# The order of TensorE's work inside an attention step of a four-layer Flamingo block

## The chip, the cores and the metric

The kernel runs on one core of a Trainium2 chip. The core's engines work from queues of their own and wait for each other by semaphores: TensorE (PE, with its weight loads PEld), VectorE (DVE), ScalarE (ACT), GpSimd (POOL) and the sync engine (SP), which issues transfers. The time is device microseconds for one execution. In the profile, L728 is line 728 of the kernel.

## The reference, cut to what matters

Four layers, each a cross-attention (16 heads of 16 dimensions, 8 sequences of 256 tokens) and a feed-forward part. Only the attention is touched. For layer 0 it is

```python
scores = jnp.einsum('bhqd,bhkd->bhqk', q, k) / scale
scores = jnp.where(mask == 0, jnp.asarray(NEG, scores.dtype), scores)   # layer 0 alone
attn = jax.nn.softmax(scores, axis=-1)
out = jnp.einsum('bhqk,bhkd->bhqd', attn, v)
```

and layers 1 to 3 are the same without a mask, with projections before and behind.

## The kernel before

Each layer's attention is 64 steps. A step is one sequence and two heads, and it is worked off in six stages on TensorE, named as the functions in the code:

- `select` (lines 695 to 698): four matmuls with a selection matrix stack the high and low parts of q and k of two heads into bank 0. ScalarE copies the bank to `qk` (line 1200, `sel_done`).
- `scores_nat` (712): four matmuls, queries by keys, into banks 1 and 2, each on half of the array's rows (49 rows from partition 0 or 64). In layer 0 two more matmuls (719) on the whole array add the mask. VectorE takes the negated row maxima, one reduction for each head (1599, `max_done`), into `nm`.
- `max_rows` (728): two 128x128 transposes bring these maxima into bank 6. VectorE adds them to the stack in `qk` (1606, `maxT_done`).
- `scores_key` (739, mask 746 in layer 0): the same scores, keys by queries, the maximum already subtracted, into banks 3 and 4. ScalarE takes the exponentials (1207, `exp_done`) into `probs` or `xng`.
- `times_v` (764), in every second step, for two steps at once: sixteen matmuls on four strips of 32 columns of the array, into bank 5. VectorE copies the result (1612, `pv_done`).
- `back` (778), in every second step: two 128x128 transposes into bank 7, which VectorE divides by the sums (1619, 1622, `o_done`).

The stages form a software pipeline. In turn k TensorE runs `select` of step k, `scores_nat` of k-1, `max_rows` of k-2, `scores_key` of k-3, `times_v` of k-4 and `back` of k-5. The first two sequences are written out and the other six run in a loop of three turns of sixteen steps; a short list of the same stages empties the pipeline. VectorE has its own fixed order in turn k: the two reductions of step k-1, the addition of k-2, the copy of k-4 if that is odd, the division of k-5 if that is odd. ScalarE's is the copy of stack k, then the two exponentials of k-3. Each instruction waits for the semaphores named in the stage. `max_rows` of step n waits until both reductions of n are done and, since bank 6 is single, until the addition of step n-1 has read it. `scores_nat` of n waits for the stack of n and for both reductions of n-1.

Of the kernel before, what the change touches and what calls it, by code (L numbers as in the profile page):

```python
# [88 lines left out]
def build(nc, io, upto=8):  # L89

    ctx = ExitStack()
    with ctx:
# [499 lines left out]
        def _(pe):  # L592
            pe.wait_ge(const_in, 32)

            def transposes(u, g):

                pe.wait_ge(xn_ready, GROUPS * u + g + 1)
                at = xT_bank(u, g)
                same = [n for n in range(g) if xT_bank(u, n) == at]
                if same:  # L600

                    pe.wait_ge(*((x0l_done, same[-1] + 1) if u == 1 else (xT_done, GROUPS * (u - 1) + same[-1] + 1)))
                for c in range(KC):
                    for t in range(4):
                        mm = pe.transpose(PS[:, at + c, t * P:(t + 1) * P],  # L605
                                          xn_slot(u, g)[:, t, c * P:(c + 1) * P], ident[:])
                mm.then_inc(xT_mm, 1)
# [42 lines left out]
            def project(l):  # L650
                if l == 0:
                    for g in range(GROUPS):
                        transposes(0, g)
                    pe.wait_ge(consts, 4)
                    return
                if l == 1:
                    for g in range(GROUPS):
                        if g == GROUPS - 1:
                            transposes(2, 0)
                        keys_values(l, g)  # L660
                    for g in range(GROUPS):
                        queries(l, g)
                else:

                    keys_values(l, 0)
                    keys_values(l, 1)
                    for g in range(GROUPS):
                        if g + 2 < GROUPS:
                            keys_values(l, g + 2)
                        transposes(2 * l, g)  # L670
                        queries(l, g)

            def attend(l, i):

                s0 = STEPS * l + 2 * PAIRS * i
                j0 = QUADS * l + PAIRS * i
                peeled = isinstance(i, int)
                for k in range(2 * PAIRS):
                    for stage, lag in ((select, 0), (scores_nat, 1), (max_rows, 2), (scores_key, 3), (times_v, 4),
                                       (back, 5)):  # L680
                        n = k - lag
                        if n >= 0 or not peeled:
                            stage(l, s0 + n, n % (2 * PAIRS), 2 * i + n // PAIRS, j0 + n // 2)
# [98 lines left out]
            def out_transposes(l, b):  # L782

                b0, p = B * (l - 1) + b, b % 2
                pe.wait_ge(o_done, QUADS * l + QUADS // B * (b + 1))
                if b >= 2:
                    pe.wait_ge(oTr_done, b0 - 1)
                for kc in range(KC):
                    for qt in range(2):
                        mm = pe.transpose(PS[:, p, kc * 256 + qt * P:kc * 256 + (qt + 1) * P],  # L790
                                          onat[:, 2 * b + qt, kc * P:(kc + 1) * P], ident[:])
                mm.then_inc(oTr_mm, 1)

            def out_project(l, b):

                b0, p = B * (l - 1) + b, b % 2
                if b == 0:
                    pe.wait_ge(bo_v, 2 * l)
                pe.wait_ge(oTr_done, b0 + 1)
                if b >= 2:  # L800
                    pe.wait_ge(xo_done[l], b - 1)
                for qt in range(2):
                    o = PS[:, 2 + p, qt * D:(qt + 1) * D]
                    pe.matmul(o, ones_r[:], bo_s[:], start=True, stop=False)
                    for kc in range(KC):
                        mm = pe.matmul(o, oTs[:, p, kc * 256 + qt * P:kc * 256 + (qt + 1) * P], wproj[:, 3, kc, :],  # L806
                                       start=False, stop=(kc == KC - 1))
                mm.then_inc(wo_mm, 1)

            def router(l, g):  # L810

                if g == 0:
                    pe.wait_ge(wg_in, 16 * l)
                else:
                    pe.wait_ge(lg_done[l], g)
                    to_tokens(l, g - 1)
                for kc in range(KC):
                    mm = pe.matmul(PS[0:8, 7, :], wg[:, kc, :], xnT[:, kc, ds(g * 512, 512)],
                                   start=(kc == 0), stop=(kc == KC - 1))
                mm.then_inc(lg_mm[l], 1)  # L820

            def to_tokens(l, g):
                pe.wait_ge(lg_done[l], g + 1)
                if g == 3:
                    pe.wait_ge(route_v[l], 1)
                for t in range(4):
                    mm = pe.transpose(PS[:, 4 + g % 3, 8 * t:8 * t + 8], lgT[:, t * P:(t + 1) * P], ident[0:8, 0:8])
                mm.then_inc(lgn_mm[l], 1)
# [44 lines left out]
            def feed():  # L873

                todo = [(n, j) for n in range(GROUPS) for j in range(NJ[0])]
                pe.wait_ge(w0l_done, 1)
                hidden(*todo[0])
                hidden(*todo[1])
                for at, (n, j) in enumerate(todo):
                    if at + 2 < len(todo):  # L880
                        hidden(*todo[at + 2])
                    outputs(n, j)
# [109 lines left out]
            def to_rows(bank, column):  # L992

                for t in range(4):
                    mm = pe.transpose(PS[:, bank, t * P:(t + 1) * P], column(t).broadcast_to([P, P]), ident[:])
                return mm
# [71 lines left out]
            for l in lo_l:  # L1068
                u = 2 * l
                project(l)  # L1070
                attend(l, 0)
                with pe.Fori(1, B // 2) as i:
                    attend(l, i)

                for k in range(5):
                    for stage, lag in ((scores_nat, 1), (max_rows, 2), (scores_key, 3), (times_v, 4), (back, 5)):
                        n = k - lag
                        if n < 0:
                            stage(l, STEPS * (l + 1) + n, n % (2 * PAIRS), B + n // PAIRS, QUADS * (l + 1) + n // 2)
                if l:  # L1080
                    out_transposes(l, 0)
                    for b in range(B):
                        if b + 1 < B:
                            out_transposes(l, b + 1)
                        if b == 0 and l == 3:

                            pe.wait_ge(o_done, QUADS * (l + 1))
                            pe.wait_ge(q3_v, 1)
                            pe.matmul(PS[:, 7, 0:2], ones[:], q3[:, 0:2], start=True, stop=True).then_inc(q3_mm, 1)
                        out_project(l, b)  # L1090
                if not ffn(l):
                    continue
                u += 1
                if l:
                    pe.wait_ge(xo_done[l], B)

                if l == 3:

                    pe.wait_ge(q3_rows, 1)
                    for g in range(GROUPS):  # L1100
                        to_rows(4 + g, lambda t: s1[:, 4 * g + t:4 * g + t + 1]).then_inc(row_mm, 1)
                transposes(u, 0)
                for g in range(GROUPS):
                    if g + 1 < GROUPS:
                        transposes(u, g + 1)
                    if l in (1, 2):
                        pe.wait_ge(xT_done, GROUPS * 2 * l + g + 1)
                        router(l, g)
                if l in (1, 2):
                    to_tokens(l, GROUPS - 1)  # L1110
                if l == 0:
                    feed()
                elif l < 3:
                    sparse(l)
                else:
                    quantised()
# [1068 lines left out]
```

## Time and profile before

| what | value |
|---|---|
| median of 3 runs (lowest, highest) | 2042.24 us (2040.77, 2047.74) |
| profiled execution, time and span | 2042.09 us, 2040.3 us |
| TensorE busy, 11223 matmuls | 1744.3 us, 85% |
| VectorE busy | 1258.6 us, 62% |
| ScalarE busy | 819.6 us, 40% |
| GpSimd busy | 426.2 us, 21% |
| mean granted TensorE clock | 0.918 of 2.4 GHz |

The share of TensorE says little by itself, as a matmul's duration covers its way through the pipeline and overlaps that of the next one. How long a group of matmuls really holds the engine is the distance between its first start and the first start of the next group. The timeline merges neighbours of one line into a row ("x4"). The idle time in square brackets stands in front of an instruction, with what ended it. The attention stages of the four layers start, by the first `select` of each, at 37.6, 452.2, 1146.7 and 1689.1 us, and the last `select` of each is at 245.4, 611.9, 1310.4 and 1850.6 us.

### The profile page before, as it was taken

The page shows a single profiled execution, that of the slowest core. Times are in us where ns is not written, and L with a number is a line of the kernel's source. Part 1 is how long each engine was busy: PE and PEld are TensorE (multiplying, and loading weights), DVE is VectorE, ACT ScalarE, POOL GpSimd, SP SyncE. Part 2 cuts the span into 40 slices and gives each one's busy share as a digit, 9 for nine tenths or more (in the row PEclk, how much of TensorE's full clock was granted, in tenths as well). Part 3 has the DMA queues.
Part 4 walks back from the last instruction along what each step waited for, and adds up shares of the span by engine and source line. Part 5 has one row for each costly group of instructions (what it writes and reads, how often), then busy time and mean ns, then how long its engine had stood idle before and what let it go on. Part 6 is the DMA issues. An engine that isn't in the chain of part 4 may idle for free.

```text
span 2040.3 us, 34969 instructions
## 1 busy us (share of the span) xinstructions
PE 1744.3 (85%) x11223; PEld 1194.3 (59%) x11224; DVE 1258.6 (62%) x2740; ACT 819.6 (40%) x1442; POOL 426.2 (21%) x283
## 2 busy tenths in 40 slices
PE   3999959989996379998998799954899968999585
PEld 2555548856664157776775466631677735666333
DVE  6666663347785834443426577666355476786787
ACT  3555534426662123332321366611333225664332
POOL 2000120000002473345305100033635140002000
PEclk9999969998998689998998699976999987999888
DMA  5004020010000134221012100002432230000000
GB/s 179 22 22 157 0 65 1 20 64 2 1 0 2 44 110 170 94 72 62 31 47 80 50 2 0 0 12 72 165 122 85 80 103 1 1 0 1 0 11 31
DMA packets 65609, 101.09 MB, mean 50 GB/s; under 512 B 6824, under 2 KB 49998, under 8 KB 65392
## 3 DMA queue, kind: packets, MB, share of 16 engines
q1 hardware_dynamic: 51952, 55.85, 8.4%
q0 software_dynamic: 13568, 44.05, 6.5%
q8 instruction: 56, 0.92, 0.2%
q14 instruction: 33, 0.27, 0.0%
HBM read 69.86 MB, written 30.02 MB: 49 GB/s over the span
## 4 chain that ended last, share of the span: by engine, by line
PE 73%; DVE 11%; POOL 6%; issue 5%; ACT 2%; DMA 1%; SPq 0%; DVEq 0%; POOLq 0%
PE PS L764 6%; PE PS L712 6%; PE PS L739 6%; PE PS L728 4%; PE PS L921 4%; PE PS L944 3%; PE PS L695 3%; PE PS L946 3%; PE PS L945 3%; PE PS L806 3%; PE PS L923 3%; PE PS L922 2%; PE PS L918 2%; POOL xs_sorted L571 2%; PE PS L932 2%
## 5 line engine op out<-in xcount | busy, mean ns | idle before, releaser
L1599 DVE TENSOR_REDUCE nm<-PS 128x2 f32<-128x512 f32 x512 | 329.9, 687 | 121.3 <-PE PS L712 79.8
L1200 ACT ACTIVATE qk<-PS,cols 128x512 fp32r<-128x512 f32 x256 | 176.4, 689 | 111.2 <-PE PS L698 110.7
L1207 ACT ACTIVATE xng<-PS 128x512 f32<-128x512 f32 x256 | 139.0, 595 | 89.7 <-PE PS L739 51.6
L1207 ACT ACTIVATE probs<-PS 128x512 f32<-128x512 f32 x256 | 139.0, 595 | 88.5 <-PE PS L739 49.4
L488 POOL COPY vbuf<-vall 128x512 f32 (+1 forms) x32 | 19.7, 624 | 649.5 <-PE PS L764 622.0
L542 POOL TENSOR_TENSOR whi<-wslot,zero 128x4096 fp32r<-128x4096 f32 (+1 forms) x16 | 84.8, 5303 | 329.9 <-PE PS L946 194.8
L1273 ACT ACTIVATE hn<-PS 128x512 f32<-128x512 f32 x117 | 69.9, 597 | 179.5 <-PE PS L923 179.5
L944 PE MATMUL PS<-whi,hh 128*128 x468 | 141.8, 303 | 0.0
L1278 ACT ACTIVATE hh<-PS 128x512 fp32r<-128x512 f32 x117 | 65.7, 595 | 180.6 <-PE PS L932 180.6
L712 PE MATMUL PS<-qk 49*128 49x256 f32 x1024 | 135.0, 343 | 2.1 <-DVE nm L1599 2.1
L946 PE MATMUL PS<-wlo,hh 128*128 x468 | 133.9, 286 | 0.0
L945 PE MATMUL PS<-whi,hl 128*128 x468 | 133.7, 286 | 0.0
L739 PE MATMUL PS<-qk 49*128 49x256 f32 x1024 | 132.1, 337 | 1.1 <-ACT xng L1207 0.8
L605 PE MATMUL PS<-ident,xng 128*128 128x128 f32 x192 | 34.2, 340 | 106.2 <-DVE xng L1474 81.1
L728 PE MATMUL PS<-ident,nm 128*128 128x128 f32 x512 | 112.0, 302 | 2.1 <-DVE qk L1606 2.1
L695 PE MATMUL PS<-q_hi,sel 128*128 (+1 forms) x256 | 101.4, 396 | 14.0 <-issue 10.7
L544 POOL TENSOR_TENSOR wlo<-wslot,whi 128x4096 fp32r<-128x4096 f32 (+1 forms) x16 | 107.9, 6746 | 1.3
L921 PE MATMUL PS<-whi,xh 128*128 x234 | 106.5, 455 | 0.0
L1606 DVE TENSOR_TENSOR qk<-PS,qk 128x256 fp32r<-128x256 f32 x256 | 106.0, 414 | 0.5 <-PE PS L728 0.5
L739 PEld LDWEIGHTS PS<-qk 49*128 49x128 f32 x1024 | 78.7, 190 | 46.9 <-issue 46.9
L1885 DVE TENSOR_TENSOR hl<-PS,hh 128x512 fp32r<-128x512 f32 x117 | 77.2, 687 | 45.0 <-ACT hh L1278 45.0
L712 PEld LDWEIGHTS PS<-qk 49*128 49x128 f32 x1024 | 80.8, 195 | 40.0 <-issue 7.1
(294 smaller groups left out, 3979.4 us busy)
## 6 DMA issues: line engine op xcount, KB each, us to landing
wslot<-W_dram POOLq DMA_DIRECT2D x16, 1024.0 KB, 8.5
ys_sorted<-yo SPq DMA_DIRECT2D x78, 128.0 KB, 1.7
wide<-ctxT_dram SPq DMA_DIRECT2D x16, 512.0 KB, 5.4
wslot<-W_dram POOLq DMA_DIRECT2D x16, 512.0 KB, 5.8
xg<-xs_sorted SPq DMA_DIRECT2D x62, 128.0 KB, 2.0
xs_sorted<-yo SPq DMA_DIRECT2D x1, 4992.0 KB, 23.9
wproj<-wproj_dram SPq DMA_DIRECT2D x3, 1024.0 KB
wslot<-W_dram SPq DMA_DIRECT2D x2, 1152.0 KB, 9.5
```

The source lines that it names most:

```text
L695: pe.matmul(PS[:, 0, 0:256], sel[:, v, :], q_hi[:, oc, at], start=True, stop=False)
L712: mm = pe.matmul(PS[:, 1 + h, qt * S:(qt + 1) * S], qk[rows, k % 4, qt * P:(qt + 1) * P], qk[rows, k % 4, 256:512], start=(l > 0 or qt == ...
L728: mm = pe.transpose(PS[:, 6, qt * P:(qt + 1) * P], nm[:, k % 2, qt, :], ident[:])
L739: mm = pe.matmul(PS[:, 3 + h, kt * S:(kt + 1) * S], qk[rows, k % 4, 256 + kt * P:256 + (kt + 1) * P], qk[rows, k % 4, 0:256], start=(l > 0 ...
L764: mm = pe.matmul(PS[32 * strip:32 * strip + 32, 5, 0:256], vbuf[:, (k // PAIRS) % 2, kt, (DH + 1) * head:(DH + 1) * head + 32], probs_at(n ...
L921: pe.matmul(PS[:, 1 + h, :], xh[:, p, c, :], hi[:, w], start=False, stop=False)
L944: pe.matmul(o, hh[:, j, :], hi[:, w], start=False, stop=False)
L945: pe.matmul(o, hl[:, j, :], hi[:, w], start=False, stop=False)
L946: mm = pe.matmul(o, hh[:, j, :], lo[:, w], start=False, stop=(j == nj - 1))
L1200: nc.scalar.activation(qk[:, k % 4, :], PS[:, 0, :], ACT.Identity, bias=col("max_row")).then_inc(sel_done, 1)
L1207: nc.scalar.activation(probs_at(k, h), PS[:, 3 + h, :], ACT.Exp, scale=SCALE).then_inc(exp_done, 1)
L1599: nc.vector.tensor_reduce(nm[:, k % 2, :, at:at + 1], PS[:, 1 + h, :].rearrange("p (q n) -> p q n", q=2), AX.X, ALU.max, negate=True).then ...
```

## The change

Both lists of stages, that of the steps and that which empties the pipeline, are written in another order. The lags, the stages, their waits and their data stay, and so does the order of the other engines.

```diff
@@ -676,8 +676,8 @@
                 j0 = QUADS * l + PAIRS * i
                 peeled = isinstance(i, int)
                 for k in range(2 * PAIRS):
-                    for stage, lag in ((select, 0), (scores_nat, 1), (max_rows, 2), (scores_key, 3), (times_v, 4),
-                                       (back, 5)):
+                    for stage, lag in ((select, 0), (max_rows, 2), (back, 5), (scores_nat, 1), (scores_key, 3),
+                                       (times_v, 4)):
                         n = k - lag
                         if n >= 0 or not peeled:
                             stage(l, s0 + n, n % (2 * PAIRS), 2 * i + n // PAIRS, j0 + n // 2)
@@ -1073,7 +1073,7 @@
                     attend(l, i)
 
                 for k in range(5):
-                    for stage, lag in ((scores_nat, 1), (max_rows, 2), (scores_key, 3), (times_v, 4), (back, 5)):
+                    for stage, lag in ((max_rows, 2), (back, 5), (scores_nat, 1), (scores_key, 3), (times_v, 4)):
                         n = k - lag
                         if n < 0:
                             stage(l, STEPS * (l + 1) + n, n % (2 * PAIRS), B + n // PAIRS, QUADS * (l + 1) + n // 2)
```

TensorE in the kernel before, layer 1, from the last matmul of a selection to the start of the next; the semaphores that an instruction waits for are in brackets:

```order
L698 MATMUL PS<-k_lo,sel 128x256
L712 MATMUL PS<-qk 128x256 [waits max_done,sel_done]
L712 MATMUL PS<-qk 128x256 x3
L728 MATMUL PS<-ident,nm 128x128 [waits maxT_done,max_done]
L728 MATMUL PS<-ident,nm 128x128
L739 MATMUL PS<-qk 128x256 [waits exp_done,maxT_done]
L739 MATMUL PS<-qk 128x256 x3
L778 MATMUL PS<-ident,pvs 128x128 [waits o_done,pv_done]
L778 MATMUL PS<-ident,pvs 128x128
L695 MATMUL PS<-q_hi,sel 128x256 [waits sel_done]
```

And in the changed kernel, at the same place:

```order
L698 MATMUL PS<-k_lo,sel 128x256
L728 MATMUL PS<-ident,nm 128x128 [waits maxT_done,max_done]
L728 MATMUL PS<-ident,nm 128x128
L778 MATMUL PS<-ident,pvs 128x128 [waits o_done,pv_done]
L778 MATMUL PS<-ident,pvs 128x128
L712 MATMUL PS<-qk 128x256 [waits max_done,sel_done]
L712 MATMUL PS<-qk 128x256 x3
L739 MATMUL PS<-qk 128x256 [waits exp_done,maxT_done]
L739 MATMUL PS<-qk 128x256 x3
L695 MATMUL PS<-q_hi,sel 128x256 [waits sel_done]
```

The transposes of the maxima (728) and of the output (778) now both stand in front of the scores (712), and the two kinds of scores (712, 739) follow each other directly. The waits are the same; those of 728 and 778 now stand in front of the scores of step k-1 in the queue.

TensorE in layer 0, where the mask's matmuls (719, 746) belong to the scores, before:

```order
L698 MATMUL PS<-k_lo,sel 128x256
L712 MATMUL PS<-qk 128x256 [waits max_done,sel_done]
L712 MATMUL PS<-qk 128x256 x3
L719 MATMUL PS<-wslot,bar 128x512 x2
L728 MATMUL PS<-ident,nm 128x128 [waits maxT_done,max_done]
L728 MATMUL PS<-ident,nm 128x128
L739 MATMUL PS<-qk 128x256 [waits exp_done,maxT_done]
L739 MATMUL PS<-qk 128x256 x3
L746 MATMUL PS<-wslot,bar 128x512 x2
L778 MATMUL PS<-ident,pvs 128x128 [waits o_done,pv_done]
L778 MATMUL PS<-ident,pvs 128x128
L695 MATMUL PS<-q_hi,sel 128x256 [waits sel_done]
```

And in the changed kernel:

```order
L698 MATMUL PS<-k_lo,sel 128x256
L728 MATMUL PS<-ident,nm 128x128 [waits maxT_done,max_done]
L728 MATMUL PS<-ident,nm 128x128
L778 MATMUL PS<-ident,pvs 128x128 [waits o_done,pv_done]
L778 MATMUL PS<-ident,pvs 128x128
L712 MATMUL PS<-qk 128x256 [waits max_done,sel_done]
L712 MATMUL PS<-qk 128x256 x3
L719 MATMUL PS<-wslot,bar 128x512 x2
L739 MATMUL PS<-qk 128x256 [waits exp_done,maxT_done]
L739 MATMUL PS<-qk 128x256 x3
L746 MATMUL PS<-wslot,bar 128x512 x2
L695 MATMUL PS<-q_hi,sel 128x256 [waits sel_done]
```

Here too 728 and 778 have moved in front of 712. Each group of scores still has its mask behind it.

VectorE in layer 1, two turns, the same in both kernels:

```order
L1599 TENSOR_REDUCE nm<-PS 128x2 [waits maxT_mm,nat_mm]
L1599 TENSOR_REDUCE nm<-PS 128x2 [waits nat_mm]
L1606 TENSOR_TENSOR qk<-PS,qk 128x256 [waits maxT_mm]
L1612 COPY pvs<-PS 128x256 [waits oT_mm,pv_mm]
L1599 TENSOR_REDUCE nm<-PS 128x2 [waits maxT_mm,nat_mm]
L1599 TENSOR_REDUCE nm<-PS 128x2 [waits nat_mm]
L1606 TENSOR_TENSOR qk<-PS,qk 128x256 [waits maxT_mm]
L1619 RECIPROCAL rc<-PS 128x8 [waits oT_mm]
L1622 TENSOR_TENSOR wide<-PS,rc 128x2x64 [waits rc_done]
```

The addition (1606) of a step stands behind the two reductions (1599) of the step after it, and the copy (1612) behind that addition.

## Rows read from the trace of the kernel before

**Rows 1.** The page, shares of the chain of work that ended last.

```profile
PE 73%; DVE 11%; POOL 6%; issue 5%; ACT 2%; DMA 1%; SPq 0%; DVEq 0%; POOLq 0%
```

**Rows 2.** Busy time by window: PE, PEld, DVE, ACT, POOL, granted clock, DMA, GB/s.

```profile
495.00:605.00 110.00, 110.00 (x1017) 71.80 (x1014) 87.74 (x200) 75.81 (x133) 3.09 (x5) 1.00 0.00 1
...
88.00:242.00 154.00, 154.00 (x1254) 90.93 (x1251) 105.95 (x229) 79.61 (x140) 10.35 (x9) 1.00 0.19 63
1157.00:1170.00 13.00, 13.00 (x67) 8.38 (x66) 5.78 (x12) 6.41 (x12) 0.00 (x0) 0.50 0.00 0
1980.00:1990.00 10.00, 8.58 (x24) 3.21 (x22) 10.00 (x13) 5.93 (x7) 0.00 (x0) 1.00 0.15 52
1990.00:2000.00 10.00, 6.22 (x19) 3.26 (x19) 7.71 (x10) 2.03 (x3) 0.00 (x0) 0.83 0.00 0
```

**Rows 3.** Timeline, layer 1: start us, us, engine, line, operation; TensorE.

```profile
505.10 0.39 PE L695 MATMUL PS<-q_hi,sel 128*128 x1
...
505.57 0.28 PE L698 MATMUL PS<-k_lo,sel 128*128 x1
505.77 0.51 PE L712 MATMUL PS<-qk 49*128 49x256 f32 x4
506.21 0.44 PE L728 MATMUL PS<-ident,nm 128*128 128x128 f32 x2
506.58 0.50 PE L739 MATMUL PS<-qk 49*128 49x256 f32 x4
507.01 0.44 PE L778 MATMUL PS<-ident,pvs 128*128 128x128 f32 x2
507.20 0.37 PE L695 MATMUL PS<-q_hi,sel 128*128 x1
...
509.09 1.07 PE L764 MATMUL PS<-probs,vbuf 128*32 128x256 f32 x16
510.09 0.39 PE L695 MATMUL PS<-q_hi,sel 128*128 x1
```

**Rows 4.** Timeline of VectorE, the same pair.

```profile
510.23 0.42 DVE L1612 COPY pvs<-PS 128x256 f32<-128x256 f32 x1 [0.22 <-PE PS L764]
```

**Rows 5.** Timeline of all engines, end of layer 1.

```profile
614.82 0.50 PE L712 MATMUL PS<-qk 49*128 49x256 f32 x4
...
615.36 1.29 DVE L1599 TENSOR_REDUCE nm<-PS 128x2 f32<-128x512 f32 x2
...
616.56 0.41 DVE L1606 TENSOR_TENSOR qk<-PS,qk 128x256 fp32r<-128x256 f32 x1
616.89 0.20 DVE L1619 RECIPROCAL rc<-PS 128x8 f32<-128x8 f32 x1
...
617.12 0.41 PE L728 MATMUL PS<-ident,nm 128*128 128x128 f32 x2 [0.63 <-DVE qk L1606]
...
617.46 0.50 PE L739 MATMUL PS<-qk 49*128 49x256 f32 x4
```

**Rows 6.** The same, the last transposes of layer 1.

```profile
622.01 0.42 DVE L1612 COPY pvs<-PS 128x256 f32<-128x256 f32 x1 [1.34 <-PE PS L764]
...
622.49 0.44 PE L778 MATMUL PS<-ident,pvs 128*128 128x128 f32 x2 [0.55 <-DVE pvs L1612]
...
622.76 1.04 PE L790 MATMUL PS<-ident,wide 128*128 128x128 f32 x8
```

**Rows 7.** The same, a step of layer 0.

```profile
149.64 0.51 PE L712 MATMUL PS<-qk 49*128 49x256 f32 x4
...
150.51 1.29 DVE L1599 TENSOR_REDUCE nm<-PS 128x2 f32<-128x512 f32 x2 [0.88 <-PE PS L719]
150.52 0.38 PE L728 MATMUL PS<-ident,nm 128*128 128x128 f32 x2
...
154.12 0.60 PE L746 MATMUL PS<-wslot,bar 128*128 128x512 bf16 x2
...
154.66 1.07 PE L764 MATMUL PS<-xng,vbuf 128*32 128x256 f32 x16
```

## The prediction

> **What bounds the kernel now.** I read four views, in this order. The chain of waits first: TensorE is 73% of what ended last and VectorE 11% [rows 1], and the matmuls of the attention step are among its dearest lines, so the attention stages matter. Then the table of windows: in a stretch of 110.00 us inside the attention of layer 1, TensorE is busy 110.00 us, VectorE 87.74, ScalarE 75.81, at a granted clock of 1.00; layer 0 is the same picture, 154.00 of 154.00 [rows 2]. No engine lets TensorE wait there, so a step costs what TensorE needs for it, and to see what that is one must look at starts, since the durations of matmuls overlap. So third the timeline of one pair of steps: selection starts at 505.10, again at 507.20 and again at 510.09 [rows 3], 4.99 us for the pair (the first step holds the transposes of the output, the second the product with the values). Four attention stages of 64 steps are 32 pairs each; the window's 1017 matmuls at 46 to a pair give 22.1 pairs in 110 us, again 4.98. Last the end of a layer, where the pipeline runs dry and the waits hidden in the middle can be read: TensorE sits idle 0.63 us in front of the transposes of the maxima until VectorE has added the previous step's maxima [rows 5].
>
> **The change, part by part.** No instruction is added or removed, and VectorE's and ScalarE's orders stay. Two things move: what stands side by side on TensorE, and what is waited for in which order.
>
> *Switches.* TensorE works here in three shapes: on the whole array (selection, both kinds of transposes, the mask of layer 0), on two halves of the rows (scores), on four strips of columns (values). Where the shape stays, the next group follows closely: output transposes to selection, 507.01 to 507.20, 0.19 us for two transposes. Where it changes, two transposes take 506.21 to 506.58, 0.37 us [rows 3]. In layers 1 to 3 a pair now has 9 changes of shape, and 5 in the new order. TensorE's own work in the new pair, from the same rows: selection 0.47 to its last matmul (505.10 to 505.57); the transposes behind it 0.12 for the first and 0.11 for each further one (eight in a row take 1.04, two 0.38, so six more take 0.66 [rows 6, 7]); 0.20 to the scores (as 505.57 to 505.77); scores of both kinds in one run 0.22 + 0.12 + 0.12, and 0.21 to what follows; the values 1.00 (509.09 to 510.09). The step with the output transposes is 0.47 + 0.12 + 0.33 + 0.20 + 0.67 = 1.79, the other 0.47 + 0.12 + 0.11 + 0.20 + 0.67 + 1.00 = 2.57. Together 4.36 against 4.99: 0.63 us less for a pair, if nothing else decided. The 0.12 inside a run of scores is my estimate, from the spacing of selection's matmuls of the same width.
>
> The Trainium skill has the rule: "TensorEngine Tiling (Array Packing)", Key Properties, says that a change of tiling mode drains the array. The trace agrees, 0.37 against 0.19. By that rule alone this change is a gain; it is rival one below.
>
> *The new loop.* The transposes of step n's maxima (line 728) wait for two things: both maxima of step n, and that VectorE has read the bank of step n-1 (line 1606). VectorE does the maxima of n first (1599) and only then 1606 of n-1. Before, the scores of n+1 stood in front of these transposes on TensorE, so the wait had a whole step of cover. Now the scores of n+1 stand behind them, and with them the scores for the keys, the next exps, everything. That closes a loop: scores n, maxima n, 1606 of n-1, transposes n, scores n+1. What it takes can be read whole at the end of layer 1, where the same four stand in one line with nothing between [rows 5]: scores at 614.82, maxima at 615.36 (0.54), addition at 616.56 (1.20), the transposes at 617.12 (0.56, of which 0.41 is the addition and 0.15 the release), the next group of scores at 617.46 (0.34). Sum 2.64 us. TensorE's own work between two such scores, without values and output transposes, is 0.67 + 0.90 = 1.57. So TensorE waits 1.07 us there.
>
> In the other step the output transposes stand behind those of the maxima and wait for line 1612, which is behind the addition on VectorE. The addition starts 0.54 + 1.20 = 1.74 after the scores; the next instruction starts 0.33 behind it (616.56 to 616.89 [rows 5]), so 1612 at 2.07. Its data are there: the values start 0.67 after the scores, and 1612 could start 1.14 later (509.09 to 510.23 [rows 3, 4]), 1.81. It takes 0.42, and the transposes start 0.06 after its end (622.01 + 0.42 to 622.49 [rows 6]): 2.55. With 0.37 to the scores (as 506.21 to 506.58), 2.92. TensorE's work in that interval is 1.57 + 1.00 + 0.22 = 2.79, so the loop decides here too, narrowly.
>
> The new pair: 2.64 + 2.92 = 5.56 us, 0.57 more than 4.99. The release is the disputed size: 0.15 in front of line 728, 0.06 in front of 778. With 0.06 less at each the pair is 5.44 (+0.45); with 0.06 more at each, 5.68 (+0.69). I take the two rows that show these very instructions waiting.
>
> *How many pairs.* The first seven steps or so of layers 1 to 3 run at 1.2 GHz (granted clock 0.50, [rows 2]: 67 matmuls in 13 us). There TensorE's matmuls are slower, the loop hardly longer, and four switches less in a pair help: I take 1 us won in each layer, 3 in all, between 0 and 6. That leaves 28 pairs in each: 84 x 0.57 = +48 us (38 to 58). The end of a layer keeps its chain of waits, and costs nothing new.
>
> *Layer 0.* Here the mask's matmuls on the whole array stand behind each group of scores, so transposes taken out from behind them save no switch: the scores for keys still have a whole-array group in front. TensorE's pair stays at 54 matmuls x 154/1254 = 6.63 us. The loop is longer, since the maxima start 0.87 after the scores (149.64 to 150.51 [rows 7]): 0.87 + 1.20 + 0.56 + 0.34 = 2.97. TensorE's own work in the interval without values and output transposes: scores 0.44, mask with a switch behind it 0.54 (154.12 to 154.66 [rows 7]), scores 0.43, mask without one about 0.44, selection 0.36, transposes 0.43, together 2.64. So 0.33 is lost. In the other interval TensorE has 6.63 - 2.64 = 3.99 to do, against a loop of 0.87 + 1.20 + 0.33 + 0.42 + 0.06 + 0.37 = 3.25: nothing lost. VectorE's extra work of this layer (mask, residual, statistics, under 0.8 us each) falls where it waits. 30 x 0.33 = +10 us, between 0 and 16. POOL's copy of the values and the sync queue's loads wait for events that only come later; they have no part.
>
> Sum: 48 + 10 - 3 = +55 us. On the profiled execution's 2042.09 (span 2040.3 and 1.8 around it) that is 2097; the median of the runs, 2042.24, is the same to 0.01%.
>
> **Rivals.**
> One, TensorE's work decides and the drained array was the cost: 4.36 for a pair, 84 x 0.63 = 53 us less, layer 0 unchanged: 1989. For it: TensorE is busy all the time, VectorE 80% [rows 2]. Against it: a wait that TensorE cannot pass, with VectorE's order fixed, and its parts measured one by one. It decides only if the loop is under 1.57 and 2.79. Chance 0.07.
> Two, loss and gain cancel: the loop comes out near 5.0 for a pair, because TensorE's queue runs far enough ahead, or because the maxima start well before the last score is done. It needs 0.57 off rows that show the chain whole. 2042, chance 0.04.
> Three, the clock: in the new pair TensorE is idle about 0.87 of 5.56 us, busy 84% by the records. A stretch with 8.58 of 10 us busy kept 1.00, one with 6.22 had 0.83 [rows 2]. If TensorE fell to 1.2 GHz for a tenth of the 84 pairs, at 46 x 13/67 = 8.9 us a pair, it would cost 28 us more, 2125; for all of them 2380. Chance 0.08.
> The forecast has the rest, 0.81, with its own range 2080 to 2110.
>
> **How the numbers follow.** 0.3%, 6 us, is what a measurement of this kernel can tell from no change. Faster is rival one, 0.08 with a little of two; same 0.03; slower 0.89 from the forecast and rival three. The range for 8 in 10 is 2070 to 2116: below it holds the loop with short releases and layer 0 at nothing (38 + 0 - 6 = +32, 2074), above it the long ones (58 + 16 = +74, 2116).
>
> **What the profile after would show.** Waits of TensorE in the middle of attention, today none: about 90 in front of line 728 on line 1606, near 1 us each in layers 1 to 3 and 0.3 in layer 0, and short ones in front of 778 on 1612. Scores (712) 2.64 and 2.92 apart in turn; 739 starting some 0.35 after 712 with no transposes between. PE's busy share in 495 to 605 about 0.84 at clock 1.00. I am wrong if 728 shows no wait (then rival one), if the wait is there but a pair takes 5.0, if the loss sits in layer 0 instead, or if the clock of those stretches is under 1.

## The result, and the profile after

| kernel | median us (lowest to highest) | profiled: time, span |
|---|---|---|
| before | 2042.16 (2040.77 to 2047.74), 8 runs | 2042.09, 2040.3 |
| changed | 2122.72 (2119.38 to 2127.48), 8 runs | 2122.6, 2120.8 |

The ratio is 1.0393, 95% interval 1.0378 to 1.0407: slower by 81 us. 2097 was forecast, with a range up to 2116. The direction and the loop in the steps came as forecast, the size did not. A quarter of the loss (19.4 of the 80.5 us of span below) sits outside the steps, where the prediction had put a small gain or nothing.

The page of the changed kernel: span, the chain that ended last by engine, and the group of the maxima's transposes (busy us, mean ns | idle us in front of it).

```profile
span 2120.8 us, 34969 instructions
...
PE 63%; DVE 18%; issue 9%; POOL 6%; ACT 2%; DMA 1%; DVEq 0%; SPq 0%; POOLq 0%
...
L728 PE MATMUL PS<-ident,nm 128*128 128x128 f32 x512 | 108.9, 296 | 95.4 <-DVE qk L1606 90.0
```

TensorE's part of the chain fell from 73% [rows 1] to 63%, and line 728, which was hardly waited for, now has 95.4 us of idle time in front of it. The two windows, one in the middle of layer 1 and one at its end (columns as in rows 2):

```profile
495.00:605.00 110.00, 91.86 (x910) 62.05 (x908) 79.02 (x180) 67.85 (x119) 3.09 (x5) 1.00 0.00 1
...
653.00:663.00 10.00, 7.75 (x52) 4.25 (x51) 1.99 (x7) 3.34 (x6) 0.00 (x0) 0.53 0.01 2
```

In the same 110 us TensorE now runs 910 matmuls instead of 1017 [rows 2], still at a granted clock of 1.00: the waits did not cost the clock there. At the layer's end the clock is 0.53. Who waited for whom, first in layer 1 (us, times, longest), then for TensorE over the whole run:

```profile
DVE nm L1599 <- PE PS L712: 40.2, 55, 1.1
...
PE PS L728 <- DVE qk L1606: 24.5, 27, 1.0
```

```profile
PE PS L728 <- DVE qk L1606: 90.0, 108, 1.6
...
PE PS L778 <- DVE pvs L1612: 4.5, 9, 0.5
```

27 waits of 0.9 us in one layer are one in each pair. The timeline of one pair in layer 1, both engines, answers to rows 3 and 5:

```profile
506.86 0.41 DVE L1606 TENSOR_TENSOR qk<-PS,qk 128x256 fp32r<-128x256 f32 x1
...
507.42 0.41 PE L728 MATMUL PS<-ident,nm 128*128 128x128 f32 x2 [0.90 <-DVE qk L1606]
...
507.76 0.50 PE L712 MATMUL PS<-qk 49*128 49x256 f32 x4
...
508.10 0.40 PE L739 MATMUL PS<-qk 49*128 49x256 f32 x4
...
508.30 1.29 DVE L1599 TENSOR_REDUCE nm<-PS 128x2 f32<-128x512 f32 x2 [0.58 <-PE PS L712]
...
509.50 0.41 DVE L1606 TENSOR_TENSOR qk<-PS,qk 128x256 fp32r<-128x256 f32 x1
...
509.84 0.41 DVE L1612 COPY pvs<-PS 128x256 f32<-128x256 f32 x1
...
510.06 0.41 PE L728 MATMUL PS<-ident,nm 128*128 128x128 f32 x2
...
510.31 0.43 PE L778 MATMUL PS<-ident,pvs 128*128 128x128 f32 x2
...
510.67 0.51 PE L712 MATMUL PS<-qk 49*128 49x256 f32 x4
...
512.97 0.41 PE L728 MATMUL PS<-ident,nm 128*128 128x128 f32 x2 [0.90 <-DVE qk L1606]
...
513.31 0.50 PE L712 MATMUL PS<-qk 49*128 49x256 f32 x4
```

Scores (712) start at 507.76, 510.67 and 513.31. The transposes in front of them (728) start 0.15 us after the addition's end (506.86 + 0.41 to 507.42), the output transposes (778) 0.06 after the copy's (509.84 + 0.41 to 510.31). Over the steps of layer 1 the medians of the two intervals are 2.64 and 2.91 us, as forecast (2.64, 2.92). Both kinds of scores now start 0.34 apart (507.76, 508.10). In layer 0 the loop is there too, but with little idle time in front of 728, about 0.15 us. The selection in front of it ends at 160.67 here, and the timeline does not list so short a wait:

```profile
158.19 0.50 PE L712 MATMUL PS<-qk 49*128 49x256 f32 x4
...
159.05 1.29 DVE L1599 TENSOR_REDUCE nm<-PS 128x2 f32<-128x512 f32 x2 [1.32 <-PE PS L719]
...
160.81 0.41 PE L728 MATMUL PS<-ident,nm 128*128 128x128 f32 x2
...
161.15 0.50 PE L712 MATMUL PS<-qk 49*128 49x256 f32 x4
```

There the medians of the intervals are 2.97 and 4.05 us, forecast at 2.97 and 3.99.

Where the 80.5 us of span lie, from the first starts of 695, 712 and 778 in both traces (first select to 8th scores; 8th to 64th scores; 64th scores to the last output transposes):

| stretch | layer 0 | layer 1 | layer 2 | layer 3 | sum |
|---|---|---|---|---|---|
| filling | +3.8 | +2.3 | -1.6 | +1.3 | +5.8 |
| steps | +10.2 | +17.0 | +17.0 | +17.0 | +61.1 |
| emptying | +1.5 | +2.4 | +3.5 | +3.5 | +10.9 |
| everything between the attentions | | | | | +2.7 |

### The profile page after: what moved, and what is told of

It reads as the page before. It is cut to its first block, busy times and chain, and to the rows that moved or that the text cites. A ratio compares the mean times of both kernels' runs of the same rounds, so it can differ in the third digit from the quotient of the medians.

```text
span 2120.8 us, 34969 instructions
## 1 busy us (share of the span) xinstructions
PE 1730.7 (82%) x11223; PEld 1185.0 (56%) x11224; DVE 1252.1 (59%) x2740; ACT 819.2 (39%) x1442; POOL 426.2 (20%) x283
## 4 chain that ended last, share of the span: by engine, by line
PE 63%; DVE 18%; issue 9%; POOL 6%; ACT 2%; DMA 1%; DVEq 0%; SPq 0%; POOLq 0%
PE PS L764 6%; PE PS L712 6%; DVE nm L1599 5%; PE PS L728 4%; PE PS L921 3%; PE PS L944 3%; PE PS L946 3%; PE PS L945 3%; PE PS L806 2%; PE PS L923 2%; PE PS L922 2%; PE PS L918 2%; POOL xs_sorted L571 2%; PE PS L932 2%; DVE qk L1606 2%
## 5 line engine op out<-in xcount | busy, mean ns | idle before, releaser
L728 PE MATMUL PS<-ident,nm 128*128 128x128 f32 x512 | 108.9, 296 | 95.4 <-DVE qk L1606 90.0
L712 PE MATMUL PS<-qk 49*128 49x256 f32 x1024 | 134.4, 342 | 0.0
L728 PEld LDWEIGHTS PS<-ident,nm 128*128 128x128 f32 x512 | 54.6, 145 | 128.2 <-DVE nm L1599 113.3
L695 PE MATMUL PS<-q_hi,sel 128*128 (+1 forms) x256 | 106.4, 416 | 14.0 <-issue 10.7
L739 PE MATMUL PS<-qk 49*128 49x256 f32 x1024 | 113.3, 300 | 0.0
L712 PEld LDWEIGHTS PS<-qk 49*128 49x128 f32 x1024 | 80.2, 194 | 45.9 <-issue 39.5
```

What stands on the lines that cost most here:

```text
L712: mm = pe.matmul(PS[:, 1 + h, qt * S:(qt + 1) * S], qk[rows, k % 4, qt * P:(qt + 1) * P], qk[rows, k % 4, 256:512], start=(l > 0 or qt == ...
L728: mm = pe.transpose(PS[:, 6, qt * P:(qt + 1) * P], nm[:, k % 2, qt, :], ident[:])
L739: mm = pe.matmul(PS[:, 3 + h, kt * S:(kt + 1) * S], qk[rows, k % 4, 256 + kt * P:256 + (kt + 1) * P], qk[rows, k % 4, 0:256], start=(l > 0 ...
```

## The experiments

Eleven kernels ran. All times are medians, with the ratio to the kernel before on the same chip and its 95% interval.

### Which of the two lists costs what

Two kernels separate the list of the steps from the list that empties the pipeline. The first is the changed kernel with its emptying list put back:

```diff
-                    for stage, lag in ((max_rows, 2), (back, 5), (scores_nat, 1), (scores_key, 3), (times_v, 4)):
+                    for stage, lag in ((scores_nat, 1), (max_rows, 2), (scores_key, 3), (times_v, 4), (back, 5)):
```

> The changed kernel with the list that empties the pipeline (five turns at the end of each layer) put back in the old order; the steps keep the new one. Theory A (the 11 us lost between the last scores_nat and the last back of the four layers come from the new order of that list: back now stands in front of scores_key, so scores_key of the last step queues behind a wait for the copy of the values): 8 to 11 us less than the changed kernel, about 2112, and the stretch from the last scores_nat to the last back of layers 1 to 3 falls from 10.3 to 11.4 us to about 8. Rival B (those 11 us come from TensorE's clock, which the waits of the steady state pull down at the end of a layer): the stretch stays at 10 to 11 us, 2120 to 2123. Between: if half is order and half clock, 2117.

Measured: 2102.33 us, 1.0295 (1.0262 to 1.0328), 20 us less than the changed kernel. The second is the kernel before with the new emptying list alone, the same lines the other way round:

> The kernel before, with only the emptying list in the new order. Theory A (order): 8 to 11 us more than before, 2050 to 2053, all of it behind the last scores_nat of each layer; the pair of steps stays at 4.99 us. Rival B (clock pulled down by the waits of the steady state): nothing lost here, 2042.

Measured: 2063.12 us, 1.0101 (1.0068 to 1.0134), 21 us more than the kernel before. So the two lists add up: some 60 us by the steps, some 20 by a list of five turns that runs once in a layer. Both expectations had the direction right by theory A, and half of the size that was measured. The timeline of the second kernel at the end of layer 1:

```profile
623.47 0.50 PE L739 MATMUL PS<-qk 49*128 49x256 f32 x4
...
623.90 1.89 PE L764 MATMUL PS<-probs,vbuf 128*32 128x256 f32 x16
...
625.83 0.42 DVE L1612 COPY pvs<-PS 128x256 f32<-128x256 f32 x1 [1.83 <-PE PS L764]
...
626.31 0.69 PE L778 MATMUL PS<-ident,pvs 128*128 128x128 f32 x2 [0.53 <-DVE pvs L1612]
...
626.93 0.80 PE L739 MATMUL PS<-qk 49*128 49x256 f32 x4
...
628.90 1.94 PE L764 MATMUL PS<-xng,vbuf 128*32 128x256 f32 x16 [1.17 <-ACT xng L1207]
...
631.86 1.92 PE L790 MATMUL PS<-ident,wide 128*128 128x128 f32 x8
```

and the same place in the kernel before:

```profile
617.46 0.50 PE L739 MATMUL PS<-qk 49*128 49x256 f32 x4
...
617.89 1.07 PE L764 MATMUL PS<-probs,vbuf 128*32 128x256 f32 x16
...
619.23 0.50 PE L739 MATMUL PS<-qk 49*128 49x256 f32 x4 [0.26 <-ACT xng L1207]
```

Before, the last scores_key (739) follows the one ahead of it by 1.77 us and waits for an exponential only. With the new list the output transposes (778) stand in front of it: it waits for the values (764), their copy (1612) and 778, and comes after 3.46. The last exponentials, values and transposes hang on it.

Not all of these 3.46 us are the order's. The granted clock falls to 0.50 at 624.0, just as the values start, and they take 1.89 us instead of 1.07. What the same list costs at a granted clock of 1.00 stands in layer 2 of the kernel with halved maxima (below), which has this list and keeps the clock:

```profile
1307.45 0.50 PE L739 MATMUL PS<-qk 49*128 49x256 f32 x4
1307.88 1.07 PE L764 MATMUL PS<-probs,vbuf 128*32 128x256 f32 x16
...
1309.87 0.50 PE L739 MATMUL PS<-qk 49*128 49x256 f32 x4
```

There it is 2.42 us: 0.65 over 1.77 by the order, and the other 1.04 of the 3.46 by the lower clock. Layer 0 of the kernel with the new emptying list agrees. Its clock stays at 1.00 until 262.2, behind the last 778 (259.2), and from the 64th scores to that 778 it takes 0.6 us more than before. Layers 1 to 3 take 2.9, 3.0 and 3.5 more, and there the clock falls at 624.0, 1330.6 and 1873.3, in the middle of the emptying.

Of the 23.5 us by which the profiled span of this kernel is longer, 3.9 are the 64th scores themselves, which also stand behind 778 (1.0 in each layer), 10.0 lie between them and the last 778, and 9.6 outside both. By order alone that would be 4 x (1.0 + 0.65) = 6.6 us, an estimate from the rows above. Of the rest, 7.4 us (10.0 - 4 x 0.65) lie within the emptying and go with the clock. A window behind the emptying, in this kernel and before:

```profile
626.00:636.00 10.00, 7.97 (x37) 4.85 (x37) 1.68 (x6) 2.28 (x4) 0.00 (x0) 0.50 0.01 2
```

```profile
622.00:632.00 10.00, 9.17 (x44) 6.53 (x44) 3.08 (x7) 2.28 (x4) 0.00 (x0) 1.00 0.00 0
```

The eight transposes of line 790 take 1.92 us there and took 1.04 [rows 6]. The clock stays at 0.50 from 624.0 for 17 us in this kernel; before, TensorE kept 1.00 through the end of layer 1, until 651.9. How the 9.6 us divide between clock and chance in the phases behind is not settled. In the first kernel the drop is there too in layers 1 and 2 (644.4 and 1357.8), in spite of the old list, and its emptying is 1.6 and 1.7 us longer there. So rival B was partly right: the clock at the end of a layer can be lost with the old list as well, when the new order of the steps stands in front of it.

Which of the two moves in the emptying list does it? Two more kernels, each the kernel before with one of them:

```diff
+                    for stage, lag in ((max_rows, 2), (scores_nat, 1), (scores_key, 3), (times_v, 4), (back, 5)):
```

> The kernel before, with the emptying list in the order max_rows, scores_nat, scores_key, times_v, back: of the new list only the move of max_rows. The whole new list cost 21 us over the kernel before. Theory A (what costs is back in front of scores_key: the last scores_key waits for the values of two steps before it and their copy): most of the 21 us is gone, 2043 to 2049; what stays is the scores of the last step behind the wait for the addition, 1 us in each layer. Rival (max_rows ahead of the scores does it): 2058 to 2063.

Measured: 2043.05 us, 1.0016 (0.9995 to 1.0038): no change that can be told.

```diff
+                    for stage, lag in ((back, 5), (scores_nat, 1), (max_rows, 2), (scores_key, 3), (times_v, 4)):
```

> The kernel before, with the emptying list in the order back, scores_nat, max_rows, scores_key, times_v: of the new list only the move of back. Theory A (back in front of scores_key): 12 to 20 us more than before, 2053 to 2061, with the last scores_key of layers 1 to 3 about 6.5 us behind the last scores_nat instead of 4.6, and a granted clock of 0.5 behind it where the kernel before had 1.0. Rival (max_rows): 2042 to 2046.

Measured: 2061.58 us, 1.0086 (1.0056 to 1.0115). By first starts, the last scores_key of layers 1 to 3 comes 6.2, 6.2 and 6.7 us behind the last scores_nat, where it was 4.4 before. The granted clock falls at 625.0, 1331.6 and 1874.3, as with the whole new list; with only max_rows moved it stays at 1.00 through the end of all three layers. As far as can be told, the move of back is all of it, the lost clock included.

### The loop, taken apart

The loop should hold VectorE's addition. Here VectorE does it first in each turn, TensorE's order stays the new one:

```diff
-                for lag, stage in ((1, "max"), (2, "maxT"), (4, "pv"), (5, "divide")):
+                for lag, stage in ((2, "maxT"), (1, "max"), (4, "pv"), (5, "divide")):
```

> The changed kernel, and VectorE now does the addition of step k-2 (line 1606) before the two maxima of step k-1 (1599) in each turn; TensorE's order is that of the changed kernel. Theory A (the loop scores, maxima, addition of the step before, transposes, scores sets the step): the addition leaves the loop, which becomes 0.54 + 1.29 + 0.15 + 0.34 = 2.32 us in the step without values, and TensorE's 2.79 in the other, 5.11 for a pair against 5.56: 84 x 0.45 = 38 us less, layer 0 back to 6.68 for a pair, 10 us less, so 2070 to 2078. Rival (TensorE's groups themselves became slower in the new order, or its clock): within 3 us of 2122. Second rival (the loop through the values' copy, line 1612, is what binds): only the long interval stays at 2.9, pair 5.2.

Measured: 2057.59 us, 1.0074 (1.0049 to 1.0098), 65 us less than the changed kernel and more than expected. The short interval is 2.25, the long one 2.78, the pair 5.04; layer 0 is back at 6.68. By the spans, 55 us of the gain lie in the steps, 12 in filling and emptying, which the expectation had left out.

```profile
531.37 0.50 PE L712 MATMUL PS<-qk 49*128 49x256 f32 x4
...
531.91 1.29 DVE L1599 TENSOR_REDUCE nm<-PS 128x2 f32<-128x512 f32 x2 [0.22 <-PE PS L712]
...
533.26 0.44 PE L728 MATMUL PS<-ident,nm 128*128 128x128 f32 x2 [0.47 <-DVE nm L1599]
...
533.62 0.50 PE L712 MATMUL PS<-qk 49*128 49x256 f32 x4
533.73 0.42 DVE L1606 TENSOR_TENSOR qk<-PS,qk 128x256 fp32r<-128x256 f32 x1
```

The transposes (728) now start right behind the second maximum, 0.06 us after its end (531.91 + 1.29). In the changed kernel the same instruction starts 0.15 after the addition. The interval is 0.07 shorter than expected, mostly by that.

Next the maxima's own share, by making them shorter:

```diff
-                    nc.vector.tensor_reduce(nm[:, k % 2, :, at:at + 1], PS[:, 1 + h, :].rearrange("p (q n) -> p q n", q=2),
+                    nc.vector.tensor_reduce(nm[:, k % 2, :, at:at + 1], PS[:, 1 + h, :].rearrange("p (q n) -> p q n", q=2)[:, :, 0:P],
```

> The changed kernel, with the maxima (line 1599) taken over the first 128 of the 256 keys only, so that part of the maximum is left out; everything else as in the changed kernel. Theory A (maxima are in the loop, one for one): each reduction is about 0.27 us shorter, the short interval 2.64 becomes 2.10, the long one TensorE's own 2.79: 4.89 for a pair, 57 us less, and 10 less in layer 0, so 2050 to 2060. Rival (what binds is not VectorE): within 5 us of 2122.

Measured: 2029.63 us, 0.9941 (0.9920 to 0.9962), 93 us less than the changed kernel. The short interval is 2.11, the long one 2.78. The steps gave 57 us in layers 1 to 3 and 9.7 in layer 0, as expected; the expectation had left out filling (17.7 us less than in the changed kernel) and emptying (9.4 less), where a part is the clock: in layers 2 and 3 this kernel keeps 1.00 through the emptying, and the changed one does not. The same edit in the kernel before:

> The kernel before, with the maxima taken over the first 128 of the 256 keys only, so that part of the maximum is left out. Theory A (the maxima are not on the path in the kernel before, only in the changed one): the pair stays at 4.99 us, what can be won is in the filling and emptying of the pipeline, at most 8 us: 2034 to 2042. Rival (shorter maxima are worth as much in any order): 60 to 90 us less, 1950 to 1980.

Measured: 2045.08 us, 1.0024 (1.0007 to 1.0041); the pair stays at 4.99. So one and the same shortening of VectorE's work is worth 93 us in the new order and nothing in the old. That is what a loop looks like, against an engine that is merely busy.

### One transpose at a time

Only the transposes of the maxima in front of the scores, in the steps:

```diff
+                    for stage, lag in ((select, 0), (max_rows, 2), (scores_nat, 1), (scores_key, 3),
+                                       (times_v, 4), (back, 5)):
```

> The kernel before, with only the transposes of the maxima (max_rows) moved in front of scores_nat in the steps; back stays last, and so does the old emptying list. The changes of shape in a pair are 5, as in the changed kernel. Theory A (the loop of 2.64 us binds in every interval where TensorE has less than that to do): the short interval 2.64, the long one 2.64 to 2.66 as the output transposes no longer wait in it, so 5.29 for a pair: 84 x 0.30 = 25 us more than before, layer 0 some 4 more, and 1 to 5 for the filling: 2070 to 2078. Rival (it takes both moves to lose time): 2042 or faster, as 4 changes of shape are gone.

Measured: 2072.46 us, 1.0144 (1.0121 to 1.0168). The intervals are 2.64 and 2.64, with the wait in front of 728:

```profile
547.54 0.50 PE L712 MATMUL PS<-qk 49*128 49x256 f32 x4
...
549.93 0.41 PE L728 MATMUL PS<-ident,nm 128*128 128x128 f32 x2 [0.80 <-DVE qk L1606]
550.27 0.50 PE L712 MATMUL PS<-qk 49*128 49x256 f32 x4
```

Only the output transposes in front of the scores:

```diff
+                    for stage, lag in ((select, 0), (back, 5), (scores_nat, 1), (max_rows, 2),
+                                       (scores_key, 3), (times_v, 4)):
```

> The kernel before, with only the output transposes (back) moved in front of scores_nat in the steps; max_rows stays behind scores_nat, the old emptying list stays. Changes of shape as before. Theory A (a second chain: the values, their copy by VectorE, the output transposes, then the scores): the short interval about 1.95, the long one 0.67 + 0.57 for scores and transposes, 1.14 from the values to the copy, 0.42 + 0.06 + 0.37, about 3.2, so 5.18 for a pair: 16 us more, 3 in layer 0, 2058 to 2064. Rival (the output transposes are hidden, their move costs nothing): 2042.

Measured: 2059.00 us, 1.0083 (1.0062 to 1.0105), with intervals of 1.90 and 3.22 us. The chain can be read off:

```profile
545.07 1.07 PE L764 MATMUL PS<-probs,vbuf 128*32 128x256 f32 x16
...
546.29 0.42 DVE L1612 COPY pvs<-PS 128x256 f32<-128x256 f32 x1
...
546.77 0.44 PE L778 MATMUL PS<-ident,pvs 128*128 128x128 f32 x2
...
547.14 0.50 PE L712 MATMUL PS<-qk 49*128 49x256 f32 x4
```

Values at 545.07, their copy ends at 546.71, the transposes start 0.06 later, the scores behind them. Each move puts a piece of VectorE's work between two scores: 32 us for the one, 18 for the other. Both together cost 60, 10 more than the sum. In the long interval of the changed kernel (2.91 us, against 2.64 with the first move alone) the output transposes wait for a copy that stands behind the addition.

### The same shapes side by side, without the loop

If fewer changes of shape are worth 0.63 us in a pair, an order that has them and no loop must be faster than both kernels. Here both kinds of scores are adjacent, and the transposes of a step stand behind the scores of the next, next to the selection:

```diff
+                    for stage, lag in ((select, 0), (scores_nat, 1), (scores_key, 3), (times_v, 4),
+                                       (back, 5), (max_rows, 2)):
```

> The kernel before, with the steps in the order selection, scores_nat, scores_key, times_v, back, max_rows; the old emptying list stays. The two kinds of scores follow each other and the transposes stand next to selection, 5 changes of shape in a pair, but the transposes of a step stand behind the scores of the next, so that nothing waits in a loop. Theory A (the gain by fewer changes of shape is real, 0.63 us by the rows, and only the loop ate it): 4.36 to 4.55 for a pair, TensorE without waits in the middle of layers 1 to 3, 1990 to 2006. Rival (VectorE, with some 4.2 us of work in a pair, or ScalarE takes over): 4.8, 2026. Rival (fewer changes of shape are worth nothing): 2042.

Measured: 1987.42 us, 0.9719 (0.9689 to 0.9750), faster than either. The intervals are 1.88 and 2.60, the pair 4.50. Of the 51.8 us by which the profiled span is shorter, 41.2 lie in the steps. Another 15.2 lie in the filling, 8.2 of them in layer 2, where a granted clock of 0.50 lasts 10.2 us at the start instead of 27.3. So not all of the 2.8% is the changes of shape themselves.

```profile
520.65 0.44 PE L728 MATMUL PS<-ident,nm 128*128 128x128 f32 x2
520.84 0.36 PE L695 MATMUL PS<-q_hi,sel 128*128 x1
...
521.49 0.51 PE L712 MATMUL PS<-qk 49*128 49x256 f32 x4
521.83 0.40 PE L739 MATMUL PS<-qk 49*128 49x256 f32 x4
522.16 0.44 PE L778 MATMUL PS<-ident,pvs 128*128 128x128 f32 x2
522.43 0.38 PE L728 MATMUL PS<-ident,nm 128*128 128x128 f32 x2
522.57 0.36 PE L695 MATMUL PS<-q_hi,sel 128*128 x1
```

```profile
480.00:580.00 100.00, 97.68 (x1023) 70.67 (x1018) 88.28 (x200) 76.15 (x133) 3.70 (x6) 1.00 0.00 1
```

Transposes to selection 0.19 and 0.14, scores to scores 0.34: what [rows 3] showed for one neighbour holds for all. Some 1023 matmuls fit in 100 us, where the kernel before had 1017 in 110. The pair is 0.14 over the 4.36 that TensorE's own work came to. VectorE, 88.28 busy of 100, is waited for once in nearly every pair, by about 0.15 us: the last maximum ends at 523.32 and the next scores start at 523.37, 0.36 behind the last matmul of the selection, where it was 0.20 [rows 3].

In layer 0 one more change of shape can go, by taking the values between the mask and the second scores:

```diff
+                    for stage, lag in ((select, 0), (scores_nat, 1),
+                                       *(((scores_key, 3), (times_v, 4)) if l else ((times_v, 4), (scores_key, 3))),
+                                       (back, 5), (max_rows, 2)):
```

> The order of the steps in which the scores come first (selection, scores_nat, scores_key, times_v, back, max_rows), which took 1987 us, with times_v in front of scores_key in layer 0 alone. There the mask's matmuls on the whole array stand behind each group of scores; with the values between the first mask and the second scores one change of shape in a pair falls away, 0.17 to 0.20 us. Theory A (each change of shape costs TensorE about 0.15 to 0.2 us where nothing waits): the pair of layer 0 falls from 6.64 to about 6.46, 30 x 0.18 = 5 us less, 1979 to 1984. Rival (changes of shape are not what the gain came from): within 2 us of 1987, or slower where the values now wait for the exps.

Measured: 1982.76 us, 0.9707 (0.9683 to 0.9731). The pair of layer 0 falls from 6.64 to 6.50, 30 x 0.14 = 4 us, as the medians say; the intervals of the two ratios overlap, so that the pair shows it and the time does not. It is the best version of the study.

Not tried: two banks for the transposed maxima in turn, so that the wait for line 1606 falls away and VectorE's order stays. All eight banks are taken, and with the two halves of one bank in turn TensorE would write into the bank that VectorE reads; no run tried what that does.

## Why the prediction was right and wrong, point by point

**TensorE bound before, changes of shape cost it.** Right. 0.63 us in a pair were worked out; the order without the loop has 0.49 of them (41 us of the steps), the rest is a wait for VectorE.

**The new loop.** Right to 0.01 us: 2.64 and 2.91 measured, 2.64 and 2.92 from rows of the pipeline's end [rows 5, 6]. Shown by three edits: the addition out of the loop, the maxima halved, and the halved maxima in the old order as a control. With 0.16 us more in every eighth pair, at the turn of the loop, a pair costs 0.58 more than before, against 0.57.

**Layer 0.** Right: 2.97, and 0.34 lost in a pair (0.33 forecast). TensorE's own pair was read 0.05 short, at 6.63 from a count of matmuls; by first starts it was 6.68 before. The long interval, 4.05 against 3.99 forecast, is that difference. The steps of all four layers, with the old emptying list, are 57.8 us longer than before; 58 had been forecast.

**Filling.** Wrong in sign: 3 us won in layers 1 to 3 by four changes less, it said. They lost 2.0 in the changed kernel and 0.9 with the old emptying list. The first two intervals between scores of layer 1 were 2.27 and 2.24 us, as few stages run then, and are 2.80 and 3.19: the loop binds there from the second step on, and that had no term. The cold steps behind take 3.19 where 3.22 stood. What is left varies with the moment at which the clock rises. In layer 0 TensorE still runs matmuls of 0.79 us at 50 us in the changed kernel and has them at 0.50 from 48 on before. With the same steps and the old emptying list the clock is up by 43.7 already, and the filling of layer 0 costs 1.0 instead of 3.8.

**Emptying.** This is the step that failed: "The end of a layer keeps its chain of waits, and costs nothing new." It costs 20 us by the runs (20.4 one way, 21.3 the other). I had followed only the wait that [rows 5] shows, and not the second list of the diff, where back moved in front of scores_key. For the steps the wait for the copy was in the sum, in the 2.92; for the end of a layer it was not. From one scores_key to the last it is now 0.43 to the values, 1.14 to their copy, 0.42 for it, 0.06 to the transposes and 0.37 to the scores [rows 3, 4, 6], 2.42 us where 1.77 stood. The 64th scores come 1.0 us later in the same way. That is about 6.6 us in four layers at a granted clock of 1.00. The rest goes with the clock for the most part, at least 7.4 us within the emptying. In layers 1 to 3 it falls to 0.50 in the midst of these waits, where it had stayed at 1.00 through nearly all of the emptying. Neither had a term.

**The clock.** Rival three had the place wrong. In the steps it stayed at 1.00 with TensorE busy 91.86 of 110 us; it fell where a layer ends, and there it was worth more than the order itself.

**The range.** 58 + 16 above had no room for the emptying, since its cost was given no bound at all. With the two bounds that the text had for the steps and 0 to 20 for the list, 2122 would have lain inside, but the 20 is known only from the runs; the rows of the kernel before give only the 6.6.

## What to carry to other kernels

Before an instruction is moved ahead on one engine, write down the circle that its wait closes with the other engine's fixed order, and add it up from rows where the pipeline runs dry: there it stands uncovered, and here it came out to 0.01 us. A gain by neighbours of one shape is real, but look for the order that has it without a wait in front of the instructions that feed the next turn. And every list that a diff touches needs its own sum, also one that runs five turns in a layer: no other work covers a wait there, and a lower clock behind it can cost more than the wait.

## What the runs showed of the hardware

- Where the array's shape stays, the next group follows four score matmuls of 256 columns after 0.34 us (521.49 to 521.83) and two transposes after 0.14 to 0.19 (522.43 to 522.57, 507.01 to 507.20). Between two changes of shape it is 0.44 and 0.37 (505.77 to 506.21 to 506.58).
- The first transpose of the maxima, with the same two waits in every kernel, starts 0.06 us after the last maximum's end where that comes last, and 0.15 after the addition's end where that does. The output transposes start 0.06 after the copy's end. Why the addition takes longer to release it was not tried.
- The granted clock did not fall where TensorE was idle for 0.9 us in every 5.6. It did fall at a layer's end, at 624.0 with the new emptying list, 0.9 us after the end of a wait of 1.56 us, and at 644.4 with the old list behind the new steps, after waits of 0.90, 0.23 and 0.60. It stayed at 1.00 through one of 1.20 us, with only max_rows moved. What decides it is not shown. The 10 to 17 us behind such a fall ran at 1.2 GHz.
